# A two-layer decoder on eight cores: another order for the first transfers of the input queue

## The chip, the cores and the metric

The kernel runs on the 8 NeuronCores of one Trainium2 chip, four for each of the two batch elements. All eight run the same program on their own inputs; no core waits for another. The time is the device time in microseconds (us) of the slowest core. Every core has the engines PE (matmul), DVE, ACT and POOL, and SP, which here does nothing but issue transfers and wait on semaphores. SP has one DMA queue, which the core's 16 DMA engines serve together.

## The reference, cut to what matters

For each batch element (S = 1024 rows, D = 256 columns, T = 77 context rows, 16 heads of 16 columns):

```python
x = x + L0_xattn(layernorm(x), ctx)       # causal self-attention, cross-attention, feed-forward, three layer norms
x = x + L0_ffn(layernorm(x))              # one linear layer plus a low-rank term
x = x + L1_xattn(layernorm(x), ctx, ctx)  # masked cross-attention
x = x + L1_ffn(x)                         # gated causal attention over 8 experts, then a gated mixture of 8 experts

# inside L0_xattn, the first stage and the only one that the change touches:
q = einsum('bsd,hde->bhse', n, Wq1); k = ... Wk1; v = ... Wv1 + bv1
p = softmax(where(causal, q @ k.T / 4, -inf)); sa = p @ v
```

The weights in the first stage are Wq1, Wk1 and Wv1 (256 x 256 each) and the vector bv1.

## The kernel before, in words

Every core keeps its batch element in SBUF: X holds the 1024 rows as eight tiles of 128 rows, loaded in two chunks of four tiles.

The program opens like this. DVE takes the statistics of a chunk (L1893), POOL raises the variance to the power -1/2 (L2464), ACT normalizes (L1583), PE turns the tiles (L908) and ACT copies them out (L1593). Then thirteen projection steps follow (`project`). Steps 0 to 7 compute 512 columns of q or k each; steps 9 to 12 compute v. Step 0 needs chunk 0 alone, but PE turns the tiles of chunk 1 ahead of the matmuls of step 1, so steps 1 and later stand behind the second chunk of X. The first five steps run on their own; the other eight run between the maxima of the first group.

q and k are split into three bf16 parts (ACT L1628, L1633; DVE L1940, L1948). SP stores them to HBM (`store_parts`, tensor qk_parts) and loads them again as "packs" of four heads each (`load_pack`: ten DMAs, 1,536 KB), since the heads have to come to lie on other partitions. Four groups of four heads are worked off. For each group PE first computes all score rows and DVE takes their maxima (L2146, 32 reductions a group); "neg" turns the negated maxima (PE L1099), DVE splits them into three parts (L2157 to L2162), and SP writes them as three extra rows into the pack (L1516, here the "row transfer"). Only then may PE compute the scores that ACT exponentiates (L1672). The maxima of group 1 run at the end of group 0's turn, and so on. PE runs twelve idle matmuls just ahead of the first score, and eight ahead of the first maximum.

The order of the work on PE, ACT, DVE and POOL comes from one list (`attention_plan`), which all four walk through. SP's order is written out by hand. In the kernel before, SP issues every load of the first half of the kernel first: X, the weights wq1, wk1, wv1, the context, BC (fifteen vectors repeated on 128 partitions, 1,920 KB), wq2, wk2, wv2, small vectors, sims and gates, pick and future (which core owns which tiles, and its causal mask), wk3 and wv3, the masks, wt. Then come the stores and loads of the packs, and then the row transfer of group 0. All of these go into the same queue; each DMA raises a semaphore when it has landed, and an engine waits only on the semaphores of what it reads.

Of the kernel before, what the change touches and what calls it, by code (L numbers as in the profile page):

```python
# [21 lines left out]
ALU = mybir.AluOpType  # L22
ACT = mybir.ActivationFunctionType
AX = mybir.AxisListType

P = 128
# [7 lines left out]
B = 1  # L34
# [438 lines left out]
def build(nc, a, out):  # L473

    ctx = ExitStack()
    with ctx:
# [31 lines left out]
        def w6(n):  # L508
            return W6[:, n * KC * D:(n + 1) * KC * D].rearrange("p (k f) -> p k f", k=KC)
# [127 lines left out]
        def gate_part(n, w, i):  # L637
# [3 lines left out]
            if i >= TILES:  # L641
# [12 lines left out]
               for piece in (BC[:, 6:10, :].rearrange("p n f -> p (n f)"), region(13824, EXPERTS * HA))]  # L654
# [149 lines left out]
                 "bk3": 1, "sims": 2, "gates": 2, "wf1": 1, "wf2": 1, "wt": 1, "lora": 4, "w1": 1, "w2": 1,  # L804
                 "wq3": 1, "wk3": 1, "wv3": 1, "wqkv": 2, "wo": 1, "masks": 2, "own": 2}
        load_sem = {name: sem("ld_" + name) for name in loads}

        def load(eng, name, dst, src):
            eng.dma_start(dst, src).then_inc(load_sem[name], 16)
# [596 lines left out]
        def _(sp):  # L1406
            def wload(name, dst, key, pattern="(k p) f -> p k f", **kw):
                load(sp, name, dst, a[key].rearrange(pattern, **kw))

            xd = a["x"].rearrange("(i p) d -> p i d", p=P)  # L1410
            for k in range(CHUNKS):
                sp.dma_start(X[:, 4 * k:4 * k + 4, :], xd[:, 4 * k:4 * k + 4, :]).then_inc(x_in[k], 16)
                if k == 0:
                    wload("wq1", w6(0), "wq1", p=P)
                    wload("wk1", w6(1), "wk1", p=P)
            load(sp, "ctx", ctxT[:, :, :], a["ctxT"].rearrange("(k p) t -> p k t", p=P))
            wload("wv1", w6(2), "wv1", p=P)
            load(sp, "bc", BC[:, :, :], a["bcast"].rearrange("(o n) d -> o n d", o=1).broadcast_to([P, len(BCAST), D]))
            for n, name in enumerate(("wq2", "wk2", "wv2")):
                wload(name, w6(3 + n), name, p=P)  # L1420
            load(sp, "bf1", bf1c[:, :], a["bf1"])
            load(sp, "bq3", bq3c[:, :], a["bq3"])
            load(sp, "bk3", bk3c[:, :], a["bk3"])
            for n, name in enumerate(("sim1", "sim2")):
                load(sp, "sims", sims[:, n, :, :], a[name].rearrange("(k p) e -> p k e", p=P))
            for n, name in enumerate(("gates1", "gates2")):
                load(sp, "gates", gates[:, n, :],
                     a[name].rearrange("(o e) -> o e", o=1).broadcast_to([P, EXPERTS]))
            load(sp, "own", pick[:, :], a["pick"])
            load(sp, "own", future, a["future"])  # L1430
            for n, name in enumerate(("wk3", "wv3")):
                wload(name, W3[:, n, :, :], name, p=P)
            load(sp, "masks", MASKS, a["mask_st"].rearrange("(i p) t -> p i t", p=P))
            load(sp, "masks", MASKB,
                 a["mask_bt"].rearrange("(o b) t -> o b t", o=1).broadcast_to([P, B, T]))
            wload("wt", WEFF, "wt", p=P)

# [18 lines left out]
            def load_pack(n):  # L1456
                for w in range(2):
                    load_half_pack(n, w)
# [13 lines left out]
            for w in range(2):  # L1472
                store_parts(0, 1, w)
            for w in range(2):
                sp.wait_ge(parts_out[w], 32)
            load_pack(1)
            for v in range(2, 4):
                sp.wait_ge(parts_out[v], 16)
            load_pack(2)

            def send_queries(c):
# [92 lines left out]
        def _(act):  # L1574
# [66 lines left out]

            loaded(act, "gates")
            nc.scalar.activation(gates[:, :, :], gates[:, :, :], ACT.Exp, scale=-1.0).then_inc(sig_ready, 1)

            def evacuate_part(c, i):
# [11 lines left out]
            for op, n, *at in attention_plan():  # L1657
                if op == "project":
                    project(0, *at)
                elif op == "score":  # L1660
# [4 lines left out]
                    if step_exp == 0:  # L1665

                        act.wait_ge(own_ready, 1)
                    arrived(act, key)
# [188 lines left out]
        def _(dve):  # L1857
# [69 lines left out]

            loaded(dve, "bc")
            def project(b, step):
# [30 lines left out]
            def masks():  # L1960

                loaded(dve, "masks")
                for b in range(B):
# [4 lines left out]
                    v.tensor_scalar(keep, keep, 1.0, -BIG, ALU.subtract, ALU.mult).then_inc(hide_ready, 1)  # L1968

            loaded(dve, "sims")  # L1970
            v.tensor_tensor(simsq[:, :, :, :], sims[:, :, :, :], sims[:, :, :, :], ALU.mult).then_inc(sim_ready, 1)

# [165 lines left out]
            for op, n, *at in attention_plan():  # L2138
                if op == "project":
                    project(0, *at)  # L2140
                elif op == "max":
                    j, st = at
                    key = ("max", n, j, st)
                    bank = uses[key][0]
                    arrived(dve, key)
                    ins = v.tensor_reduce(negm[:, n % 2, TPB * j + st:TPB * j + st + 1],  # L2146
# [3 lines left out]
                elif op == "neg":  # L2150
# [3 lines left out]
                    if n >= 2:  # L2154
# [8 lines left out]
                                    ALU.subtract).then_inc(mparts_ready, 1)  # L2163
                    if n == 0:
                        arrived(dve, "simsum")
                        ins = v.tensor_copy(siminv[:, :, :], PS[:, 7, 0:2 * EXPERTS].rearrange("p (n e) -> p n e", n=2))
                        released(ins, "simsum")
                    elif n == 1:
                        unit_columns()
# [477 lines left out]
```

## Time and profile before

| what | value |
|---|---|
| median of 3 runs | 612.4 us (611.34 to 615.17) |
| profiled execution | 611.76 us, of which the slowest core's span is 610.0 us (core 2) |
| spans of the eight cores | 597.3 to 610.0 us, granted TensorE clock 0.835 to 0.854 of full speed |
| PE busy in the span | 486.9 us (80%) |
| DVE, ACT, POOL busy | 350.9, 233.9, 179.9 us |
| SP's queue | 29,888 packets, 34.28 MB |
| chain that ended last, by engine | PE 58%, DVE 20%, DMA 7%, issue 6%, ACT 5% |

Times in the views count from the first instruction of core 2. The span is 1.8 us shorter than the time of the same execution. A "busy" PE may run at half clock; the granted clock stands in the table of stretches, 1.00 for 2.4 GHz and 0.50 for 1.2 GHz. A DMA has two times: when SP issues it, and when its last part has landed, which the view of transfers gives as time from issue to landing.

### The profile page before, as it was taken

The numbers are of one execution on the slowest core, as the hardware profiler recorded it, in microseconds if no ns is written. First come the engines' busy times: TensorE is split into PE (matmuls) and PEld (weight loads), VectorE is DVE, ScalarE is ACT, GpSimd is POOL, SyncE is SP. The second block draws the span as 40 slices with busy tenths as digits, with TensorE's granted clock in tenths as the row PEclk, the third lists the DMA queues.
The fourth block names the chain that finished last, engine by engine and source line by source line (L and its number), as shares of the span: only waits on it lengthen the run. The fifth ranks groups of instructions, "written<-read, shape, count | busy, mean of one in ns | idle before, by whom it ended". The sixth has DMA issues, their size and how long they took to land.

```text
span 610.0 us, 7994 instructions; the slowest of 8 cores (597.3 to 610.0 us)
## 1 busy us (share of the span) xinstructions
PE 486.9 (80%) x2723; PEld 292.5 (48%) x2724; DVE 350.9 (58%) x782; ACT 233.9 (38%) x518; POOL 179.9 (29%) x269
## 2 busy tenths in 40 slices
PE   5717889989998855859979595387798898697698
PEld 2303534344342214234559493253334787585598
DVE  1315977777773557246274657362633598875355
ACT  2412005657666740514652614024355113102162
POOL 1840113232323315130381702280022015507110
PEclk9777959999998985865779789786955998999979
DMA  8782970080200044650000000917002500002000
GB/s 213 205 144 62 212 101 1 2 175 10 38 4 3 0 97 59 170 69 22 0 1 1 2 1 26 312 25 159 3 2 88 189 1 1 0 1 69 1 0 18
DMA packets 30214, 37.91 MB, mean 62 GB/s; under 512 B 10314, under 2 KB 24544, under 8 KB 29536
## 3 DMA queue, kind: packets, MB, share of 16 engines
q1 hardware_dynamic: 29888, 34.28, 25.4%
q0 software_dynamic: 288, 3.15, 1.4%
q8 instruction: 22, 0.36, 0.3%
q14 instruction: 16, 0.13, 0.1%
HBM read 30.33 MB, written 6.79 MB: 61 GB/s over the span
## 4 chain that ended last, share of the span: by engine, by line
PE 58%; DVE 20%; DMA 7%; issue 6%; ACT 5%; SPq 2%; POOL 1%; DVEq 0%; ACTq 0%
PE PS L883 53%; DVE ARENA L2146 3%; DMA ARENA<-xq_parts 2%; DMA X<-in_x 2%; ACT ARENA L1672 2%; DVE ARENA L2376 2%; DVE stats L1893 2%; DMA ARENA<-qk_parts 1%; PE PS L1068 1%; DVE H L1903 1%; DVE H L1911 1%; DVE H L1920 1%; SPq L867 1%; PE PS L1198 1%; DVE ARENA L2209 1%
## 5 line engine op out<-in xcount | busy, mean ns | idle before, releaser
L883 PE MATMUL PS<-ARENA 128*17 128x512 f32 (+12 forms) x840 | 145.6, 455 | 26.0 <-DMA ARENA<-qk_parts 15.3
L2146 DVE TENSOR_REDUCE ARENA<-PS 128x1 f32<-128x128 f32 (+7 forms) x128 | 90.2, 750 | 35.2 <-PE PS L883 34.4
L1672 ACT ACTIVATE ARENA<-PS 128x512 f32<-128x512 f32 (+3 forms) x192 | 82.2, 497 | 68.5 <-PE PS L883 67.7
L883 PEld LDWEIGHTS PS<-ARENA 128*17 128x17 f32 (+4 forms) x840 | 41.3, 100 | 99.8 <-issue 40.8
L2464 POOL TENSOR_TENSOR rstd<-var,halves 128x4 f32<-128x4 f32 (+1 forms) x17 | 18.2, 1070 | 176.9 <-DVE var L1898 100.1
L2491 POOL TENSOR_SCALAR_AFFINE_SELECT ARENA<-ARENA 128x128 f32<-128x128 f32 x128 | 36.6, 296 | 93.9 <-ACT ARENA L1672 91.6
L883 PE MATMUL PS<-ARENA,W 77*17 77x512 f32 (+2 forms) x152 | 47.7, 644 | 10.2 <-DMA ARENA<-W 6.9
L883 PE MATMUL PS<-WQKVP,TRR 128*128 128x512 f32 x144 | 48.0, 416 | 4.8 <-DVE ARENA L2376 4.8
L1583 ACT ACTIVATE H<-X,lean,rstd 128x256 f32<-128x256 f32 x32 | 16.7, 590 | 60.1 <-DVE lean L1888 60.1
L883 PE MATMUL PS<-W,ARENA 96*128 96x77 bf16 x256 | 22.0, 243 | 17.2 <-DMA ARENA<-xq_parts 12.7
L883 PEld LDWEIGHTS PS<-WQKVP,TRR 128*128 128x128 f32 x144 | 28.1, 199 | 11.6 <-DVE ARENA L2376 5.9
L883 PE MATMUL PS<-TR,W 128*128 128x512 f32 x48 | 30.7, 790 | 1.6 <-ACT TR L1679 0.9
L2376 DVE SCALAR_TENSOR_TENSOR ARENA<-PS,rw,ARENA 128x256 f32<-128x256 f32 x56 | 27.1, 484 | 5.5 <-PE PS L883 3.3
L883 PEld LDWEIGHTS PS<-ARENA,W 77*17 77x17 f32 (+2 forms) x152 | 13.6, 139 | 34.0 <-issue 26.6
L883 PEld LDWEIGHTS PS<-W,ARENA 96*128 96x128 bf16 x256 | 18.5, 126 | 23.5 <-issue 16.1
L883 PE MATMUL PS<-maskq,identb 128*128 128x128 bf16 x128 | 29.2, 234 | 0.0
L883 PE MATMUL PS<-WQKVP,TRL 128*128 128x512 f32 x64 | 26.2, 410 | 0.0
L1068 PE MATMUL PS<-ident,H 128*128 128x128 f32 x48 | 11.9, 382 | 17.9 <-ACT H L1583 13.6
L883 PE MATMUL PS<-WF2P,HT 128*128 128x256 f32 x192 | 25.4, 296 | 0.0
L883 PEld LDWEIGHTS PS<-WF2P,HT 128*128 128x128 f32 x192 | 24.8, 203 | 0.1
L1747 ACT ACTIVATE ARENA<-PS 77x512 f32<-77x512 f32 x32 | 18.4, 591 | 16.0 <-PE PS L883 16.0
L2480 POOL TENSOR_TENSOR HT<-ARENA,HT 128x512 fp32r<-128x512 f32 x16 | 22.4, 1428 | 6.2 <-ACT HT L1711 6.2
(275 smaller groups left out, 883.9 us busy)
## 6 DMA issues: line engine op xcount, KB each, us to landing
ARENA<-qk_parts SPq DMA_DIRECT2D x36, 128.0 KB, 7.4
ARENA<-in_w SPq DMA_DIRECT2D x2, 2048.0 KB, 11.4
ARENA<-in_wqkv POOLq DMA_DIRECT2D x2, 1536.0 KB, 11.2
ARENA<-in_wf SPq DMA_DIRECT2D x2, 1024.0 KB, 8.0
BC<-in_bcast SPq DMA_DIRECT2D x1, 1920.0 KB, 16.7
qk_parts<-ARENA SPq DMA_DIRECT2D x4, 384.0 KB, 6.1
ARENA<-qk_parts SPq DMA_DIRECT2D x4, 384.0 KB, 5.8
qk_parts<-ARENA SPq DMA_DIRECT2D x2, 768.0 KB, 3.9
```

The lines of the kernel that those rows point to most:

```text
L867: eng.dma_start(YPACK[c][g][ROWS + r:ROWS + r + 1, :, :].rearrange("o h (t s) -> o (h t) s", s=P), ymparts[32 * g:32 * g + 32, c % 2, r, : ...
L883: return nc.tensor.matmul(o, lhsT, rhs, start=start, stop=stop, **kw)
L1068: ins = nc.tensor.transpose(PS[:, bank, P * k:P * k + P], H[:, i, P * k:P * k + P], ident[:, :])
L1583: nc.scalar.activation(H[:, i, :], X[:, i, :], ACT.Identity, scale=rstd[:, i:i + 1], bias=lean[:, i:i + 1]).then_inc(plain_ready, 1)
L1672: ins = nc.scalar.activation(PROB[GRP * (step % 2) + j][:, 0:w], PS[:, uses[key][0], 0:w], ACT.Exp, scale=HD ** -0.5)
L1747: released(nc.scalar.activation(YPROB[GRP * (n % 2) + j], PS[0:T, uses[key][0], :], ACT.Exp, scale=HD ** -0.5), key)
L1893: ins = v.bn_stats(stats[:, i, :], src[:, i, :])
L2146: ins = v.tensor_reduce(negm[:, n % 2, TPB * j + st:TPB * j + st + 1], PS[:, bank:bank + 2, :].rearrange("p b s -> p (b s)")[:, 0:P * (st ...
L2376: ins = v.scalar_tensor_tensor(out=dst, in0=src, scalar=w, in1=dst, op0=ALU.mult, op1=ALU.add)
L2464: g.tensor_tensor(rstd[:, 4 * k:4 * k + w], var[:, 4 * k:4 * k + w], halves[:, 0:w], ALU.pow).then_inc(rstd_ready, 1)
L2480: g.tensor_tensor(HT[1][f], HTF[(FCH * c + f) % 3], HT[0][f].bitcast(F32), ALU.subtract).then_inc(ht_ready, 1)
L2491: g.affine_select(out=prob, in_=prob, compare_op=ALU.is_ge, fill=0.0, base=0, pattern=[[1, P]], channel_multiplier=-1).then_inc(cleared, 1)
```

## The change

SP's order is written anew. Both chunks of X come first, then wq1, wk1, wv1, then only the first vector of BC (bv1, 128 KB). The stores and the load of pack 0 follow at once. pick, future, sims and gates are issued after the stores of the second half of q and k, ahead of pack 1. The context, wk2, wv2, wq2 and the other fourteen vectors of BC (1,792 KB) stand between pack 1 and pack 2. wk3, wv3, three small vectors, the masks and wt stand between pack 2 and the row transfer of group 0. No byte is added or dropped; BC goes in two DMAs in place of one.

Three waits move with it. DVE waits for bv1 at its first projection step, and for the rest of BC after the split of group 0's maxima. The squares of sims (one DVE instruction) move from after the fifth projection step to before the 25th maximum of group 0, with their wait. ACT's exponential of gates moves to just ahead of the first softmax exponential, with its wait. PE's and POOL's instructions keep their order.

```diff
             for k in range(CHUNKS):
                 sp.dma_start(X[:, 4 * k:4 * k + 4, :], xd[:, 4 * k:4 * k + 4, :]).then_inc(x_in[k], 16)
-                if k == 0:
-                    wload("wq1", w6(0), "wq1", p=P)
-                    wload("wk1", w6(1), "wk1", p=P)
-            load(sp, "ctx", ctxT[:, :, :], a["ctxT"].rearrange("(k p) t -> p k t", p=P))
+            wload("wq1", w6(0), "wq1", p=P)
+            wload("wk1", w6(1), "wk1", p=P)
             wload("wv1", w6(2), "wv1", p=P)
-            load(sp, "bc", BC[:, :, :], a["bcast"].rearrange("(o n) d -> o n d", o=1).broadcast_to([P, len(BCAST), D]))
...
+            load(sp, "bv1", *vectors(0, 1))
...
             for w in range(2):
                 store_parts(0, 1, w)
+            own_loads()
             for w in range(2):
                 sp.wait_ge(parts_out[w], 32)
             load_pack(1)
+            context_loads()
             for v in range(2, 4):
                 sp.wait_ge(parts_out[v], 16)
             load_pack(2)
+            later_loads()
...
-            loaded(act, "gates")
-            nc.scalar.activation(gates[:, :, :], gates[:, :, :], ACT.Exp, scale=-1.0).then_inc(sig_ready, 1)
...
-            loaded(dve, "bc")
+            loaded(dve, "bv1")
...
                     if n == 0:
+                        loaded(dve, "bc")
                         arrived(dve, "simsum")
```

SP at the start of the program, before:

```order
L1412 DMA X<-in_x 128x4x256
L809 DMA W6<-in_wq1 128x2x256
L809 DMA W6<-in_wk1 128x2x256
L1412 DMA X<-in_x 128x4x256
L809 DMA ctxT<-in_ctxT 128x2x77
L809 DMA W6<-in_wv1 128x2x256
L809 DMA BC<-in_bcast 128x3840
```

and now, down to the first store (L1477) of the q and k parts:

```order
L1417 DMA X<-in_x 128x4x256 x2
L809 DMA W6<-in_wq1 128x2x256
L809 DMA W6<-in_wk1 128x2x256
L809 DMA W6<-in_wv1 128x2x256
L809 DMA BC<-in_bcast 128x256
L1477 DMA qk_parts<-ARENA 64x3072 x2
```

The second chunk of X moves ahead of two weights, and eighteen loads that stood between wv1 and the first store are gone from there.

SP between the load of pack 1 (the last three rows of it and of pack 2 are L1440 to L1454 before) and the row transfer of group 0 (L1516, with that of group 1 behind it), before:

```order
L1440 DMA ARENA<-qk_parts 48x4x1024
L1443 DMA ARENA<-qk_parts 16x4x1024 x3
L1454 DMA ARENA<-qk_parts 16x4x1024 x6
L1516 DMA ARENA<-ARENA 1x32x128 x6
L1440 DMA ARENA<-qk_parts 48x4x1024
```

and now, from pack 2 (L1454 to L1468) to the row transfer (L1533):

```order
L1454 DMA ARENA<-qk_parts 48x4x1024
L1457 DMA ARENA<-qk_parts 16x4x1024 x3
L1468 DMA ARENA<-qk_parts 16x4x1024 x6
L809 DMA ARENA<-in_wk3 128x2x256
L809 DMA ARENA<-in_wv3 128x2x256
L809 DMA bk3c<-in_bk3 128x2
L809 DMA bf1c<-in_bf1 128x8
L809 DMA bq3c<-in_bq3 128x2
L809 DMA ARENA<-in_mask_st 128x8x77
L809 DMA ARENA<-in_mask_bt 128x77
L809 DMA WEFF<-in_wt 128x2x256
L1533 DMA ARENA<-ARENA 1x32x128 x6
```

Eight loads now stand between pack 2 and the row transfer, in the same queue; six more (pick to gates) stand ahead of pack 1, and five (the context to BC) between pack 1 and pack 2.

DVE after the maxima of group 0, with the waits, now (L2173 to L2178 are the split that the row transfer sends; siminv is the sum of squares of sims):

```order
L2173 CAST ARENA<-PS 32x128 [waits bank_full2]
L2174 TENSOR_TENSOR ARENA<-PS,ARENA 32x128 [waits dve_chain]
L2177 CAST ARENA<-ARENA 32x128 [waits bank_free2]
L2178 TENSOR_TENSOR ARENA<-ARENA 32x128 [waits dve_chain]
L2183 COPY siminv<-PS 128x16 [waits bank_full7,ld_bc]
L2162 TENSOR_REDUCE ARENA<-PS 128x1 [waits bank_full0]
```

The wait for the vectors (ld_bc) stands behind the split and ahead of the maxima of group 1 that follow it; before, it stood at the first projection step.

## Rows read from the trace of the kernel before

**Rows 1.** Chain of waits, core 2: start us, us, what.

```profile
2.35 12.71 DMA X<-in_x
...
40.77 7.69 DMA ARENA<-qk_parts
```

**Rows 2.** Timeline of PE: start, us, line, op, operands, count, idle before and releaser.

```profile
13.72 3.36 PE L883 MATMUL PS<-TR,W 128*128 128x512 f32 x4 [0.67 <-ACT TR L1593]
...
21.29 1.12 PE L908 MATMUL PS<-ident,H 128*128 128x128 f32 x4 [1.22 <-ACT TR L1593]
22.20 9.32 PE L883 MATMUL PS<-TR,W 128*128 128x512 f32 x16
...
82.53 0.31 PE L883 MATMUL PS<-ARENA 96*128 96x128 bf16 x1
...
89.60 3.77 PE L883 MATMUL PS<-identb 128*128 128x512 bf16 x12
93.21 0.66 PE L883 MATMUL PS<-ARENA 99*128 99x512 bf16 x3
```

**Rows 3.** Timeline of SP's queue, issues, same columns.

```profile
1.84 0.47 SPq L809 DMA_DIRECT2D W<-in_wk  x1
2.35 0.47 SPq L1412 DMA_DIRECT2D X<-in_x  x1
...
4.00 1.81 SPq L809 DMA_DIRECT2D BC<-in_bcast  x1
...
23.47 0.74 SPq L809 DMA_DIRECT2D WEFF<-in_wt  x1
```

**Rows 4.** Transfers by short windows: issues, KB each, us from issue to landing.

```profile
BC<-in_bcast SPq DMA_DIRECT2D x1, 1920.0 KB, 16.7
X<-in_x SPq DMA_DIRECT2D x1, 512.0 KB, 12.7
W<-in_wk SPq DMA_DIRECT2D x1, 256.0 KB, 6.6
...
WEFF<-in_wt SPq DMA_DIRECT2D x1, 256.0 KB, 7.1
```

**Rows 5.** Last two DMAs of pack 1, then of group 0's row transfer: issues, landing.

```profile
L1454 SPq DMA_DIRECT2D ARENA<-qk_parts x2: 426/897/1368, 68.0 to 68.5; - x2
...
DMA to landing us min/median/max: 8.9/9.5/10.1
...
L1516 SPq DMA_DIRECT2D ARENA<-ARENA x2: 589/1114/1640, 85.8 to 86.5; - x2
...
DMA to landing us min/median/max: 2.9/3.0/3.1
```

**Rows 6.** Stretches of core 2: busy us of each engine, PE clock, DMA share, GB/s.

```profile
core 2: us, PE busy (x) PEld busy (x) DVE busy (x) ACT busy (x) POOL busy (x), PEclk, DMA share, GB/s
12.50:15.00 2.50, 1.83 (x6) 1.04 (x6) 0.00 (x0) 0.71 (x3) 0.00 (x0) 0.63 0.89 349
20.00:30.00 10.00, 8.78 (x18) 4.26 (x18) 3.24 (x5) 4.61 (x12) 9.82 (x5) 0.66 0.77 183
48.50:54.10 5.60, 5.59 (x13) 2.35 (x14) 1.58 (x3) 0.68 (x2) 0.00 (x0) 0.50 0.14 57
63.10:88.10 25.00, 21.53 (x102) 12.44 (x101) 21.73 (x39) 0.00 (x0) 4.41 (x3) 0.73 1.00 163
91.70:110.00 18.30, 17.93 (x135) 8.78 (x133) 13.10 (x24) 11.35 (x32) 5.67 (x20) 1.00 0.01 2
```

**Rows 7.** Timeline of DVE, columns as in Rows 2.

```profile
71.44 5.88 DVE L2146 TENSOR_REDUCE ARENA<-PS 128x1 f32<-128x128 f32 x9
...
85.63 0.17 DVE L2166 COPY siminv<-PS 128x16 f32<-128x16 f32 x1 [0.45 <-PE PS L883]
```

**Rows 8.** Timeline of POOL, the masks from pick and future.

```profile
29.94 5.17 POOL L2564 TENSOR_SCALAR pickid<-ident,pick 128x128 f32<-128x128 f32 x8
35.09 2.76 POOL L2565 TENSOR_SCALAR futureb<-ARENA 128x1024 bf16<-128x1024 f32 x1
```

More of the change, by code:

```diff
@@ L804, in build @@
                  "bk3": 1, "sims": 2, "gates": 2, "wf1": 1, "wf2": 1, "wt": 1, "lora": 4, "w1": 1, "w2": 1,
-                 "wq3": 1, "wk3": 1, "wv3": 1, "wqkv": 2, "wo": 1, "masks": 2, "own": 2}
+                 "bv1": 1, "wq3": 1, "wk3": 1, "wv3": 1, "wqkv": 2, "wo": 1, "masks": 2, "own": 2}
         load_sem = {name: sem("ld_" + name) for name in loads}
@@ L1410, in _, with vectors @@
             xd = a["x"].rearrange("(i p) d -> p i d", p=P)
+            def vectors(lo, hi):
+                src = a["bcast"][lo:hi].rearrange("(o n) d -> o n d", o=1)
+                return BC[:, lo:hi, :], src.broadcast_to([P, hi - lo, D])
             for k in range(CHUNKS):
                 sp.dma_start(X[:, 4 * k:4 * k + 4, :], xd[:, 4 * k:4 * k + 4, :]).then_inc(x_in[k], 16)
-                if k == 0:
-                    wload("wq1", w6(0), "wq1", p=P)
-                    wload("wk1", w6(1), "wk1", p=P)
@@ L1416, in _ @@
-            load(sp, "ctx", ctxT[:, :, :], a["ctxT"].rearrange("(k p) t -> p k t", p=P))
+            wload("wq1", w6(0), "wq1", p=P)
+            wload("wk1", w6(1), "wk1", p=P)
             wload("wv1", w6(2), "wv1", p=P)
-            load(sp, "bc", BC[:, :, :], a["bcast"].rearrange("(o n) d -> o n d", o=1).broadcast_to([P, len(BCAST), D]))
-            for n, name in enumerate(("wq2", "wk2", "wv2")):
-                wload(name, w6(3 + n), name, p=P)
-            load(sp, "bf1", bf1c[:, :], a["bf1"])
@@ L1422, in _ @@
[L1422 to L1436, printed above, removed]
+            load(sp, "bv1", *vectors(0, 1))
+            def own_loads():
+                load(sp, "own", pick[:, :], a["pick"])
+                load(sp, "own", future, a["future"])
+                for n, name in enumerate(("sim1", "sim2")):
+                    load(sp, "sims", sims[:, n, :, :], a[name].rearrange("(k p) e -> p k e", p=P))
+                for n, name in enumerate(("gates1", "gates2")):
+                    load(sp, "gates", gates[:, n, :],
+                         a[name].rearrange("(o e) -> o e", o=1).broadcast_to([P, EXPERTS]))
@@ new lines, in context_loads, with later_loads @@
+            def context_loads():
+                load(sp, "ctx", ctxT[:, :, :], a["ctxT"].rearrange("(k p) t -> p k t", p=P))
+                for n, name in ((4, "wk2"), (5, "wv2"), (3, "wq2")):
+                    wload(name, w6(n), name, p=P)
+                load(sp, "bc", *vectors(1, len(BCAST)))
+            def later_loads():
+                for n, name in enumerate(("wk3", "wv3")):
+                    wload(name, W3[:, n, :, :], name, p=P)
+                load(sp, "bk3", bk3c[:, :], a["bk3"])
+                load(sp, "bf1", bf1c[:, :], a["bf1"])
+                load(sp, "bq3", bq3c[:, :], a["bq3"])
+                load(sp, "masks", MASKS, a["mask_st"].rearrange("(i p) t -> p i t", p=P))
+                load(sp, "masks", MASKB,
+                     a["mask_bt"].rearrange("(o b) t -> o b t", o=1).broadcast_to([P, B, T]))
+                wload("wt", WEFF, "wt", p=P)
@@ L1665, in _ @@
                     if step_exp == 0:
+                        loaded(act, "gates")
+                        nc.scalar.activation(gates[:, :, :], gates[:, :, :], ACT.Exp, scale=-1.0).then_inc(sig_ready, 1)
                         act.wait_ge(own_ready, 1)
@@ L1968, in masks @@
                     v.tensor_scalar(keep, keep, 1.0, -BIG, ALU.subtract, ALU.mult).then_inc(hide_ready, 1)
-            loaded(dve, "sims")
-            v.tensor_tensor(simsq[:, :, :, :], sims[:, :, :, :], sims[:, :, :, :], ALU.mult).then_inc(sim_ready, 1)
             def unit_columns():
@@ L2144, in _ @@
                     bank = uses[key][0]
+                    if (n, j, st) == (0, GRP - 1, ROW_ORDER[0]):
+                        loaded(dve, "sims")
+                        v.tensor_tensor(simsq[:, :, :, :], sims[:, :, :, :], sims[:, :, :, :], ALU.mult).then_inc(sim_ready, 1)
                     arrived(dve, key)
```

## The prediction, made blind

> **What bounds the kernel now.** I read the chain of waits first, for the opening alone, since every edit lies in the first 100 us. It shows the opening hanging on two waits for transfers: the second chunk of X, issued at 2.35 and 12.71 us on its way, and the last load of pack 0, 7.69 us from 40.77 [rows 1]. Then PE's timeline, for where each wait bites: step 0 of the projections runs from 13.72 to 17.08, but steps 1 to 4 start only at 22.20, behind the turns of the second chunk; the first maximum of group 1 is at 82.53; the twelve idle matmuls end at 93.37 and the first scores begin at 93.21, with no idle time between them [rows 2]. So the scores of group 0 do not wait for a transfer now; PE itself is what comes last there. From 91.7 to 110 PE is busy 17.93 of 18.30 us at full clock [rows 6]: from the first score on, a delay of PE is a delay of the kernel, and whatever moves the first score moves all that follows.
>
> Last, the transfers. On core 2 they land in the order of their issue: X's second chunk at 2.35 + 12.7 = 15.05, BC at 4.00 + 16.7 = 20.7, wt, the last of the early loads, at 23.47 + 7.1 = 30.6 [rows 3, 4]. The last load of pack 1 lands at 68.5 + 10.1 = 78.6, and the last part of the row transfer at 86.5 + 2.9 = 89.4 [rows 5]. Between 63.1 and 88.1 the DMA engines are busy all the time (share 1.00, 163 GB/s) [rows 6]: packs 1 and 2 alone fill the queue there. Between the early loads and the first store they have nothing to do.
>
> **The change, part by part.**
>
> *X's second chunk moves ahead of two weights: a gain at the start.* It takes the place in the queue that wk1 had (1,024 KB up to and with it), and wk1 landed at 1.84 + 6.6 = 8.4 [rows 3, 4]. The chain from that landing to step 1 took 22.20 - 15.05 = 7.15 us, so step 1 could start at 15.6. But step 0 then comes last: it ends at 17.08, and two pairs of turns follow, about 0.9 and 1.12 us [rows 2], which gives 19.1. Gain: 22.2 - 19.1 = **3.1 us**. Bounds: nothing, if wq1 in the late place of the second chunk (15.05) delays step 0 and the DMA engines that lagged there lag again; 5.7 us, if besides the sixteen records of steps 1 to 4 all run at full clock (9.32 us now; half of step 0's 0.84 us each, so 6.7). I take 3.1, the one that is read from waits alone. The first store waits for the parts of steps 2 and 3, so pack 0 and all behind it move up by the same 3.1.
>
> *Nineteen loads move into the busy stretch: a loss at the first score.* Their bytes follow from the shapes in the order's rows: BC 1,792 KB, six weights 1,536, future 512, masks 346.5, context 77, small ones 34; 4,297.5 KB together. In the trace of before they passed between the landing of X's second chunk and that of wt, with wv1 and bv1 (384 KB) among them: 30.6 - 15.05 = 15.5 us for 4,681.5 KB, so **14.2 us** is their share. The bounds: at the best rate of the early stretch, 349 GB/s, 12.6 us; at the poorest, 183 GB/s with a share of 0.77, so 238 GB/s if busy, 18.5 us [rows 6]. I take 14.2, as it is these very loads.
>
> None of the nineteen is free any more, for there is no gap in the queue: all of them stand in it ahead of group 0's row transfer. It landed at 89.4; it now lands at 89.4 + 14.2 = 103.6 by the old clock of the program. PE was ready at 93.2, so 3.8 us of the 14.2 are covered and **10.4 us** are not. While it waits nothing else can run: the score is next on PE, ACT waits for it, and DVE has only the maxima of group 1 left.
>
> By the Trainium skill, "DMA: Bandwidth & Descriptors", section Specifications, 435 GB/s is the ceiling of the fabric; an estimate from it is 10.1 us for the 4.40 MB, and the sum below would come out 4.1 us lower. The same page, section Queues, rings and completion order, says that each DMA engine takes the descriptors of a ring in order; the landings above agree.
>
> *The clock behind the wait.* Now the idle matmuls bring PE warm into the first score. With some 8 us of waiting behind them it comes in cold, as it does at the first maximum today: after the idle time that ends at 48.5 the granted clock is 0.50 for 5.6 us [rows 6]. In a stretch where PE is the bound this costs between nothing (if the waits of the new order keep it warm) and half of 5.6 us, 2.8. I take **2.0**, nearer the upper end, since PE is 98% busy there.
>
> *What is late next, and what stays hidden.* Times by the old clock less 3.1. The six loads ahead of pack 1 are 540 KB, 1.8 us; its last load lands at 78.6 + 1.8 - 3.1 = 77.3, and its first use is at 82.53 - 3.1 = 79.4: still in time, by 2 us in place of 4. Context and BC, 2,637 KB or 8.7 us, land at 86.0; DVE asks for them at 85.63 - 3.1 = 82.5 [rows 7] and stands for 3.5 us ahead of the last few maxima of group 1. That delay ends long before the rows arrive, so it costs nothing in this sum, but would decide if the rows were early. The six loads themselves land one pack ahead of 77.3, at 163 GB/s 9.6 us, so about 67.7. sims are needed at the 25th maximum, the last of the nine from 71.44 to 77.32 [rows 7], about 73.5 then. The masks on POOL, 5.17 + 2.76 us [rows 8], start about 67.7 in place of 29.94 and end about 75.6, ahead of the first exponential. The waits for bv1 and gates end ahead of the work they guard. The issues on SP are the same number, and the queue is never empty while it issues.
>
> **The sum.** -3.1 + 10.4 + 2.0 = +9.3 us. On the profiled execution of 611.76 us this is 621.1. That execution is 0.6 us below the median of 612.4, which I leave aside. One per cent, 6.1 us, is about what a measurement of this kernel can tell from no change.
>
> **The rivals.**
>
> *Faster: the packs leave room for the loads.* The queue moves 163 GB/s while the packs pass and 349 at its best [rows 6]. If the engines there wait more than they move, the nineteen loads could go along beside the packs for next to nothing; the wait at the score and DVE's wait for BC vanish, and the start decides alone: -3.1 to -5.7 us, about 607. It decides if the nineteen cost under 3.8 us in all, so that the rows land before 90.1 in the new program. For it: the gap between the two rates. Against: the share of 1.00, and landings that keep the order of issue, so that no load passes a pack. Chance 0.08.
>
> *About the same: the loads go faster than in the opening.* The best rate (12.6 us) leaves 8.8 uncovered; with the full gain at the start (5.7) and PE kept warm this is +3.1, 614.9. By the skill's ceiling, named above, it would be 3.6 lower still. For it: part of the early stretch was slowed by SP's own pauses. Against: all eight cores load at once, then as now. Chance 0.20.
>
> *The second chunk doesn't come earlier.* The lag at X's second chunk is one of the DMA engines, not of the order; then the start gives nothing: 611.76 + 10.4 + 2.0 = 624.2. For it: wk1, just ahead of it, landed 6.6 us earlier. Against: less is in the queue behind it now. Chance 0.12.
>
> My forecast, with the first score waiting for the rows: 0.60. Slower than 1% therefore 0.72 with the third rival; within 1% 0.20; faster 0.08.
>
> **Time and range.** 621. Up to 627: the dear end of the loads' price (18.5 us, +4.3) with part of the gain at the start. Down to 612: the second rival, and half of the way to the first.
>
> **What would show it.** In the changed profile: X's second chunk lands near 8 us and steps 1 to 4 begin near 19; the last pack 1 load lands near 77; the transfers stay at a share near 1 until about 99; PE has an idle stretch of 5 to 8 us right behind its twelve idle matmuls, released by the row transfer, first scores about 100 to 101 with the clock at 0.50. It would be wrong if the first score stood at 93 or earlier, if the row transfer landed ahead of the loads issued before it, or if the stretch behind the first score, 516.8 us of the span now, changed its length by more than 3 us.

## The result, and the profile of the changed kernel

The changed kernel takes **620.07 us** (median of 4 runs, 619.11 to 621.63) against 613.78 for the kernel before beside it (4 runs): a ratio of 1.0118, 95% interval 1.007 to 1.0167. In a second comparison it was 1.0132 (1.0083 to 1.0181). The profiled execution took 619.85 us, the span of its slowest core, now core 0, is 618.1. The forecast was 621.

Which core is slowest changes from run to run, so most figures below are means over the eight cores of a profiled execution, and for the whole time the mean of the cores' spans over all runs that the comparison uses. Executions in which the cores of one die ran slower at a lower clock are left out of the ratios and of these means. By that measure the kernel before takes 604.0 us (its profiled execution; 603.8 to 604.1 over the later comparisons), the changed one 612.6 in the first comparison and 612.1 in the second: 8.0 to 8.6 more.

| mean of 8 cores, us | before | changed | changed, second profile |
|---|---|---|---|
| X's second chunk landed | 12.1 | 8.4 | 8.2 |
| steps 1 to 4 begin / end | 19.5 / 27.6 | 17.1 / 24.2 | 17.3 / 24.4 |
| pack 0 landed | 44.4 | 40.3 | 40.4 |
| last store of group 0 and 1 landed | 63.8 | 58.7 | 58.4 |
| pack 1 / pack 2 landed | 74.1 / 83.1 | 73.1 / 90.0 | 72.5 / 89.5 |
| rows of group 0 issued / landed | 80.5 / 85.0 | 90.2 / 94.6 | 89.7 / 94.1 |
| idle matmuls end | 89.0 | 88.8 | 87.5 |
| first exponential | 89.3 | 95.3 | 94.9 |
| from there to the end | 514.7 | 518.6 | 516.9 |

So 4.1 us were won ahead of pack 0, 10.1 lost between pack 0 and the first exponential (44.9 before, 55.0 now), and some 2 to 4 behind it.

The chain that ended last, slowest core (start us, us, what). It answers to [rows 1]:

```profile
0.80 5.35 DMA X<-in_x
...
35.28 7.25 DMA ARENA<-qk_parts
...
79.65 3.12 SPq L809
82.81 1.13 SPq L809
83.98 6.54 SPq L809
...
92.30 2.70 DMA ARENA<-ARENA
95.05 11.20 PE PS L883 x49
```

X is still on it, but with its first chunk. From 56 us on the chain is a row of SP's issues, one after the other: the loads that were moved, and between them those of packs 1 and 2. It ends in the row transfer. PE's timeline, which answers to [rows 2]:

```profile
13.43 3.75 PE L883 MATMUL PS<-TR,W 128*128 128x512 f32 x4 [0.66 <-ACT TR L1610]
16.98 2.27 PE L908 MATMUL PS<-ident,H 128*128 128x128 f32 x8
19.04 7.11 PE L883 MATMUL PS<-TR,W 128*128 128x512 f32 x16
...
82.59 0.39 PE L883 MATMUL PS<-ARENA 96*128 96x256 bf16 x1 [2.00 <-DVE ARENA L2162]
...
84.31 4.31 PE L883 MATMUL PS<-identb 128*128 128x512 bf16 x12
95.05 1.14 PE L883 MATMUL PS<-ARENA 99*128 99x512 bf16 x3 [6.43 <-DMA ARENA<-ARENA]
```

Two things are new: 6.43 us of waiting behind the idle matmuls, released by the row transfer, and the first three scores, which take 1.14 us where they took 0.66 before. The idle 2.00 us at 82.59 comes from DVE, which itself waited for BC. DVE's timeline, to be laid beside [rows 7]:

```profile
78.08 0.28 DVE L2178 TENSOR_TENSOR ARENA<-ARENA 32x128 bf16<-32x128 f32 x1
81.23 0.17 DVE L2183 COPY siminv<-PS 128x16 f32<-128x16 f32 x1 [2.87 <-DMA BC<-in_bcast]
```

The first of these two lines makes the last part of the rows, so they were ready to be sent at 78.36. SP's queue, to be laid beside the issues in [rows 3, 5], shows when they were:

```profile
75.37 2.21 SPq L809 DMA_DIRECT2D ARENA<-in_wv  x1
...
83.98 6.54 SPq L809 DMA_DIRECT2D ARENA<-in_mask_bt  x1
90.56 0.44 SPq L809 DMA_DIRECT2D WEFF<-in_wt  x1
91.04 1.85 SPq L1533 DMA_DIRECT2D ARENA<-ARENA  x3
```

At 91.04, 12.7 us later: SP was still in the issues of the loads ahead, and that of one mask alone took 6.54 us. The stretches of core 0, which answer to [rows 6] (busy us of each engine, PE's granted clock, DMA share, GB/s):

```profile
11.30:26.40 15.10, 13.72 (x34) 6.53 (x35) 4.86 (x9) 9.05 (x21) 12.54 (x6) 0.77 0.00 0
44.30:54.30 10.00, 8.57 (x29) 3.51 (x27) 7.32 (x12) 3.86 (x7) 0.00 (x0) 0.89 0.00 0
60.00:94.50 34.50, 23.25 (x102) 11.72 (x100) 21.00 (x37) 0.21 (x1) 12.63 (x12) 0.70 0.99 219
94.50:102.00 7.50, 6.95 (x29) 4.50 (x29) 3.23 (x6) 3.94 (x12) 2.03 (x7) 0.50 0.00 1
```

The DMA engines do nothing from 11.3 to 26.4 and from 44.3 to 54.3. From 60 us on their share is 0.99 on the mean until the rows are in, but at first there is still room:

```profile
60.00:62.00 2.00, 2.00 (x13) 1.68 (x12) 2.00 (x4) 0.00 (x0) 0.00 (x0) 1.00 0.79 222
62.00:64.00 2.00, 2.00 (x13) 1.51 (x12) 1.70 (x4) 0.00 (x0) 0.00 (x0) 1.00 0.50 99
64.00:66.00 2.00, 1.80 (x12) 0.93 (x10) 1.69 (x5) 0.21 (x1) 1.97 (x4) 1.00 1.08 200
```

Here the six loads ahead of pack 1 pass, and half of the engines' time goes unused; shares above 1 later on hide this in the mean. Behind the first score PE has the lower of its two clocks, 0.50, for 7.5 us, where it had 1.00 before.

### The profile page after: what moved, and what is told of

It reads as the page before. It is cut to its first block, busy times and chain, and to the rows that moved or that the text cites. A ratio compares the mean times of both kernels' runs of the same rounds, so it can differ in the third digit from the quotient of the medians.

```text
span 618.1 us, 7997 instructions; the slowest of 8 cores (608.9 to 618.1 us)
## 1 busy us (share of the span) xinstructions
PE 483.5 (78%) x2724; PEld 290.8 (47%) x2724; DVE 350.3 (57%) x782; ACT 233.7 (38%) x518; POOL 179.7 (29%) x269
## 3 DMA queue, kind: packets, MB, share of 16 engines
q1 hardware_dynamic: 30032, 34.28, 24.4%
## 4 chain that ended last, share of the span: by engine, by line
PE 53%; DVE 21%; issue 7%; SPq 7%; DMA 5%; ACT 5%; POOL 1%; DVEq 0%; ACTq 0%
PE PS L883 48%; SPq L809 3%; DVE ARENA L2393 2%; ACT ARENA L1688 2%; DVE ARENA L2162 2%; SPq L1468 2%; DVE stats L1909 1%; DVE H L1919 1%; DVE H L1936 1%; DMA ARENA<-qk_parts 1%; DVE H L1927 1%; PE PS L1068 1%; DMA ARENA<-xq_parts 1%; SPq L867 1%; PE PS L1311 1%
## 5 line engine op out<-in xcount | busy, mean ns | idle before, releaser
L883 PE MATMUL PS<-ARENA 128*17 128x512 f32 (+12 forms) x840 | 147.1, 457 | 34.2 <-DMA ARENA<-qk_parts 14.7
L1688 ACT ACTIVATE ARENA<-PS 128x512 f32<-128x512 f32 (+3 forms) x192 | 82.5, 496 | 68.9 <-PE PS L883 68.2
L883 PE MATMUL PS<-ARENA,W 77*17 77x512 f32 (+2 forms) x152 | 45.7, 631 | 9.0 <-DMA ARENA<-W 5.7
L883 PE MATMUL PS<-W,ARENA 96*128 96x77 bf16 x256 | 23.3, 250 | 16.4 <-DMA ARENA<-xq_parts 11.6
L883 PE MATMUL PS<-TR,W 128*128 128x512 f32 x48 | 28.5, 740 | 1.6 <-ACT TR L1695 0.9
L883 PE MATMUL PS<-HIDE,identb 128*128 128x308 bf16 x32 | 12.4, 389 | 17.6 <-issue 17.0
L2334 DVE TENSOR_REDUCE ynegm<-PS 128x8 f32<-128x616 f32 x16 | 12.7, 800 | 23.7 <-PE PS L883 23.5
```

What stands on the lines that cost most here:

```text
L883: return nc.tensor.matmul(o, lhsT, rhs, start=start, stop=stop, **kw)
L1688: ins = nc.scalar.activation(PROB[GRP * (step % 2) + j][:, 0:w], PS[:, uses[key][0], 0:w], ACT.Exp, scale=HD ** -0.5)
L2334: released(v.tensor_reduce(out, PS[:, bank:bank + 2, 0:GRP * T].rearrange("p m (h t) -> p m h t", h=GRP), AX.X, ALU.max, negate=True), key)
```

## The experiments

In the table each run has the ratio of its time to that of the kernel before on the same chip, with its interval; the mean span over the runs compared (604.0 us for the kernel before, 603.8 to 604.1 by chip); and from its profile the means of the cores.

| run | ratio | mean span | pack 0 | rows landed | first exponential |
|---|---|---|---|---|---|
| changed kernel again | 1.0132 (1.0083 to 1.0181) | 612.1 | 40.4 | 94.1 | 94.9 |
| last loads behind the rows | 1.0064 (1.0036 to 1.0093) | 606.5 | 40.4 | 89.6 | 90.2 |
| context loads early | 0.9985 (0.995 to 1.0019) | 602.6 | 41.0 | 88.0 | 88.6 |
| rows sent by ACT | 1.0001 (0.9964 to 1.0037) | 604.2 | 40.5 | 88.0 | 89.1 |
| 40 idle matmuls | 1.0135 (1.0083 to 1.0186) | 610.8 | 40.7 | 94.5 | 95.5 |
| the same again | 1.0106 (1.005 to 1.0162) | 609.7 | 41.0 | 94.4 | 95.4 |
| only X first | 0.9972 (0.9943 to 1.0001) | 602.4 | 43.1 | 83.1 | 88.2 |
| X first, tail of loads out | 0.995 (0.9925 to 0.9975) | 600.1 | 41.0 | 81.8 | 86.3 |
| gaps filled | 0.993 (0.9903 to 0.9957) | 600.5 | 40.4 | 81.9 | 86.7 |
| the same again | 0.9969 (0.9936 to 1.0002) | 600.9 | 40.5 | 81.9 | 86.1 |
| gaps filled, no idle matmuls | 0.9929 (0.9897 to 0.996) | 598.8 | 40.5 | 81.1 | 82.5 |

### Is it the loads ahead of the rows?

The last eight loads behind the rows of group 0:

```diff
             load_pack(2)
-            later_loads()
...
                                  mparts[:, n % 2, r, :]).then_inc(mrows_in[n % SLOTS], 16)
+                if n == 0:
+                    later_loads()
```

> The changed kernel, with its last eight loads (wk3, wv3, three small vectors, the two masks, wt; about 1,120 KB) issued behind the row transfer of group 0 in place of ahead of it. Theory (transfers land in the order of issue, and the first score waits for the rows): on the mean of the cores the rows landed at 94.6 us, 4.6 us behind the last load of pack 2 (90.0); they now land about 4 us earlier, near 90.6, the first exponential follows by 4, and the time falls by about 4, to 616. PE still waits some 3 us behind its idle matmuls. Rival (what holds the first score is DVE's wait for BC, or pack 1 that lands late): neither is touched, so 620. Rival (the packs leave room, and loads pass beside them): rows land near 94 as before, 620.

The rows landed at 89.6, 4.7 us earlier than the mean of the two profiles of the changed kernel, and the mean span fell by 5.6 to 6.1. The theory holds; neither rival does. SP issued the rows at 76.9 here, yet they landed only behind pack 2 (89.0), so here it is the place in the queue that counts and not the moment of issue. What was not expected stands in PE's and DVE's timelines of its slowest core:

```profile
84.82 0.40 PE L883 MATMUL PS<-ARENA 96*128 96x256 bf16 x1 [4.54 <-DVE ARENA L2163]
...
86.54 4.90 PE L883 MATMUL PS<-identb 128*128 128x512 bf16 x12
92.24 0.66 PE L883 MATMUL PS<-ARENA 99*128 99x512 bf16 x3 [0.80 <-DMA ARENA<-ARENA]
```

```profile
83.46 0.17 DVE L2184 COPY siminv<-PS 128x16 f32<-128x16 f32 x1 [5.40 <-DMA BC<-in_bcast]
```

With the rows earlier the wait for BC begins to show: DVE stands 5.40 us, PE 4.54 behind it, the idle matmuls end at 91.4, and only 0.80 us are left to wait for the rows. PE then comes in warm.

The context loads alone put back into the opening:

```diff
             load(sp, "bv1", *vectors(0, 1))
+            context_loads()
...
             load_pack(1)
-            context_loads()
```

> The changed kernel, with the context loads alone (ctxT, wk2, wv2, wq2, rest of BC: 2,637 KB) put back into the opening, right behind bv1. Theory (the price goes by bytes ahead of the rows, 14.7 us for 4,297 KB): rows 9.0 us earlier, 94.6 to about 85.6 on the mean of the cores, under the end of the idle matmuls (about 88), so the first exponential near 88 and PE warm; time near 609. The last eight loads, still ahead of the rows, then cost nothing. Rival (small loads such as the masks are dear out of proportion, the big ones cheap): rows at 89 or later, 613 or more.

The rows landed at 88.0, 6.3 us earlier and not 9.0; the time fell all the same to that of the kernel before (0.9985). So the price does not go by bytes alone: 2,637 KB of context loads were worth 6.3 us, 2.4 for each MB, and the last eight loads 4.7 us for 1,120 KB, 4.2 for each MB. The last store landed 1.0 us later in this run than in the changed kernel (59.6); counted from there the two are worth 7.4 and 4.5 us, 2.8 and 4.0 for each MB. The rival had this right in its direction, and the time wrong. The rows still stand behind the last eight loads (wt lands at 87.5, the rows at 88.0). On the slowest core PE waits 6.02 us for them, on the mean about 2:

```profile
80.11 3.59 PE L883 MATMUL PS<-identb 128*128 128x512 bf16 x12
89.72 1.14 PE L883 MATMUL PS<-ARENA 99*128 99x512 bf16 x3 [6.02 <-DMA ARENA<-ARENA]
```

The rows sent by ACT, in the changed kernel, all loads as they are (send_max_rows holds the three lines that SP loses, with the engine as its argument):

```diff
-                for r in range(3):
-                    sp.dma_start(PACKQ[n % SLOTS][ROWS + r:ROWS + r + 1, :, :].rearrange("o j (t s) -> o (j t) s", s=P),
-                                 mparts[:, n % 2, r, :]).then_inc(mrows_in[n % SLOTS], 16)
+                if n > 0:
+                    send_max_rows(sp, n)
...
+                        act.wait_ge(mparts_ready, 1)
+                        send_max_rows(act, 0)
                         act.wait_ge(own_ready, 1)
```

> The changed kernel, with group 0's row transfer issued by ACT, on a queue of its own, in place of SP; the loads stay as they are. In the run with the last loads behind the rows SP issued the rows at 76.9 us, in the changed kernel at 90.2, since SP stood in its issues ahead of them (means of the cores). Theory (the rows are late because they stand behind the loads in one queue, not because of the bytes): ACT issues near 77 to 79, the rows land some 5 us later, about 83, far ahead of wt (94); the first exponential comes behind the idle matmuls, near 89, PE warm, time as before the change or 2 us under it, 609 to 612. Rival (the DMA engines are full of packs and loads, and a second queue gets no earlier turn): rows near 90 or later, first exponential 91 to 95, 616 to 620.

Three DMAs of 8 KB on another engine's queue take the whole loss away: ratio 1.0001. They were issued at 77.4 in place of 90.0 and landed at 88.0, on the mean just ahead of the end of the idle matmuls (88.3), though on two of the eight cores, 0 and 2, PE still waited for them. The gain at the start does not come back with this: DVE waits 3.6 us for BC (mean), which holds up the last maxima and the idle matmuls behind them (with the context loads and BC early they ended at 86.0). The rows did not land at 83, as the theory had it, nor at 90, as the rival had it. Its queues and transfers on core 0 (transfers: issues, KB each, median us from issue to landing):

```profile
80.57 2.33 ACTq L1408 DMA_DIRECT2D ARENA<-ARENA  x3
```

```profile
84.37 7.67 SPq L809 DMA_DIRECT2D ARENA<-in_mask_bt  x1
92.09 0.43 SPq L809 DMA_DIRECT2D WEFF<-in_wt  x1
```

```profile
q1 hardware_dynamic: 1318, 1.98, 96.7%
q10 hardware_dynamic: 144, 0.02, 2.3%
...
ARENA<-ARENA ACTq DMA_DIRECT2D x3, 8.0 KB, 10.1
```

The rows have a queue of their own (q10) and pass SP's loads, of which wt landed at 96.2 there. Yet they took 10.1 us for 8 KB, where they took 2.7 in the changed kernel; the engines they share were full meanwhile (share 0.99 from 80.5 to 90.7). By the Trainium skill, "DMA: Bandwidth & Descriptors", section Issuing engines are not separate DMA queues, starting DMAs on several engines saves only the time on the sequencer, which is usually small relative to the DMA itself. This run differs from that: the time on SP's sequencer was 12.6 us (90.0 to 77.4), more than the 10.1 us of the DMA. Nor was it all that was saved, since the rows issued by SP at 76.9 landed at 89.6 with eight loads fewer ahead of them, and here at 88.0 with all of them there. The same page of the Trainium skill, section Queues, rings and completion order, has each DMA engine take turns between the rows of queues it has work for; 10.1 us, neither at once nor at the end, agrees with that.

### Is it the cold clock?

40 idle matmuls in place of 12, which fill the wait for the rows:

```diff
-                            busy(12, 4)
+                            busy(40, 4)
```

> The changed kernel, with 40 idle matmuls in place of 12 ahead of the first score, which fill PE's wait for the rows. The rows land as before at 94.6 (mean of the cores). Theory (the stretch behind the first score is longer since PE comes in cold): granted clock 1.00 at the first scores, the way from the first score to ACT's first copy back from 16.8 to about 12.5 us, time lower by 2 (the prediction's term) to 4 (what the stretch behind the first exponential grew by), 616 to 618. Rival (that stretch grew because loads that land late, wt, the masks or BC, hold DVE or POOL later on): no change, 620. Below nothing: if the idle matmuls outlast the wait, up to 1 us of the gain is lost.

Its first comparison, made apart from the changed kernel's, could not tell 1.0135 from 1.0118, so both were run again beside each other:

> The changed kernel once more, beside the run with 40 idle matmuls on the same chip, so that the two can be told apart by medians: 619 to 620 if the kernel before stands at 611 to 612 there.

> The run with 40 idle matmuls once more, beside the changed kernel on the same chip. In its profile the stretch behind the first exponential was 514.0 us on the mean of the cores, 4.6 under the changed kernel's 518.6, yet its median (618.85) stood only 1.2 under that of the changed kernel, taken on another chip. Theory (cold clock worth 4 us): 3 to 4.6 us under the changed kernel of this call. Rival (the prediction's 2.0): 2. Rival (the slowest core sets the time and has its own reasons, or the profile was a good draw): 0 to 1.

The medians were 619.66 and 616.94, a difference of 2.7 with intervals that overlap (1.0132 and 1.0106). The mean spans are steadier: six executions of the changed kernel lie between 611.3 and 613.0, mean 612.1, six of this one between 608.9 and 611.3, mean 609.7. That is 2.3 less; 610.8 of its first comparison would make it 1.3. The clock did what was meant (stretches of the slowest core, second run, columns as above):

```profile
85.60:95.60 10.00, 10.00 (x42) 4.24 (x40) 1.02 (x2) 0.00 (x0) 0.22 (x1) 0.86 0.92 182
95.60:110.00 14.40, 14.03 (x115) 7.39 (x117) 11.49 (x22) 9.93 (x29) 5.08 (x18) 1.00 0.00 1
```

So coming in cold costs about 2 us (1.3 to 2.3), and the 3.9 us that the stretch behind the first exponential had grown by in the first profile (514.7 to 518.6) was partly the scatter of single executions. Two profiles of the same kernel, the one that fills the gaps, have 512.8 and 516.5 there.

### Where does the gain at the start come from?

The kernel before, with X's second chunk ahead of wq1 and wk1 and nothing else:

```diff
             for k in range(CHUNKS):
                 sp.dma_start(X[:, 4 * k:4 * k + 4, :], xd[:, 4 * k:4 * k + 4, :]).then_inc(x_in[k], 16)
-                if k == 0:
-                    wload("wq1", w6(0), "wq1", p=P)
-                    wload("wk1", w6(1), "wk1", p=P)
+            wload("wq1", w6(0), "wq1", p=P)
+            wload("wk1", w6(1), "wk1", p=P)
```

> The kernel before, with one edit alone: X's second chunk is issued ahead of wq1 and wk1. Theory (the start is a gain of its own, and it reaches the first score): the second chunk lands near 8.4 in place of 12.1 (mean of the cores), pack 0 about 4 us earlier, the rows of group 0 near 81 and ahead of the idle matmuls, first exponential near 85.5 in place of 89.3; time lower by 3 to 4, 608 to 610. By the prediction's own figure 3.1. Rival (the engines of the transfers lag at the start whatever the order, and the gain in the changed kernel came from the loads that left the opening): second chunk near 12, no change, 612 to 613. Rival (wq1 and wk1 behind the chunk hold up step 0): no gain, 612 or more.

The chunk landed at 8.3 and steps 1 to 4 ended at 25.0, 2.6 us earlier, but pack 0 landed only 1.3 earlier and the first exponential came 1.1 earlier. Both the theory's 3 to 4 and the rival with no change missed. Core 2, where the steps ended early, shows why (SP's queue, then transfers issued in the same microseconds):

```profile
21.88 0.58 SPq L809 DMA_DIRECT2D ARENA<-in_mask_bt  x1
22.50 0.71 SPq L809 DMA_DIRECT2D WEFF<-in_wt  x1
24.14 0.97 SPq L1462 DMA_DIRECT2D qk_parts<-ARENA  x1
```

```profile
qk_parts<-ARENA SPq DMA_DIRECT2D x1, 384.0 KB, 6.9
WEFF<-in_wt SPq DMA_DIRECT2D x1, 256.0 KB, 7.5
```

wt lands at 22.50 + 7.5 = 30.0, and the first store, issued at 24.14, at 31.0: it lands right behind the tail of the early loads. In the changed kernel, with an empty queue, the first store took 3.6 us on the mean (24.4 to 28.0), here 5.1 (25.9 to 31.0). This was put to the test by taking that tail away:

```diff
-            for n, name in enumerate(("wk3", "wv3")):
-                wload(name, W3[:, n, :, :], name, p=P)
-            load(sp, "masks", MASKS, a["mask_st"].rearrange("(i p) t -> p i t", p=P))
-            load(sp, "masks", MASKB,
-                 a["mask_bt"].rearrange("(o b) t -> o b t", o=1).broadcast_to([P, B, T]))
-            wload("wt", WEFF, "wt", p=P)
...
             for w in range(2):
                 store_parts(0, 0, w, GRP * HD, P)
+            for n, name in enumerate(("wk3", "wv3")):
+                wload(name, W3[:, n, :, :], name, p=P)
...
+            wload("wt", WEFF, "wt", p=P)
```

> The kernel before with X's second chunk first, and with the last loads of its opening (wk3, wv3, the two masks, wt; 1,114 KB) put behind the second pair of stores, where the queue stands empty from 44 to 54 us. With the chunk alone moved, steps 1 to 4 end 2.6 us earlier (25.0, mean of the cores) but pack 0 lands only 1.3 us earlier (43.1): the early loads land until 29.5 and the first store lands at 31.0. Theory (the first store stands in the queue behind the tail of the early loads, so the chunk's gain needs the tail gone): early loads end near 26, pack 0 near 41, first exponential near 86 to 87, 607 to 608. Rival (pack 0 is held by something else, the store and the load themselves): pack 0 near 43, 610.

The loads ahead of the first store had landed at 24.4, pack 0 landed at 41.0, the first exponential came at 86.3, ratio 0.995 (mean span 3.7 under the kernel before, against 1.6 with the chunk alone). The theory holds.

### A version that beats both

The order of the changed kernel at the start, with the other loads put where its queue was empty:

```diff
             load(sp, "bv1", *vectors(0, 1))
+            own_loads()
+            context_loads()
...
                 store_parts(0, 0, w, GRP * HD, P)
+            later_loads()
...
                 store_parts(0, 1, w)
-            own_loads()
...
             load_pack(1)
-            context_loads()
...
             load_pack(2)
-            later_loads()
```

> The changed kernel's order at the start, with the other loads put where its queue stood empty: the own loads and the context loads (3,177 KB) right behind bv1 (queue idle from 11 to 26 us on core 0), the last eight loads (1,120 KB) behind the second pair of stores (idle from 44 to 54). Theory: they take 10.5 and 4 us there, nothing stands ahead of packs 1 and 2 or of the rows, and both losses go: rows of group 0 near 81, first exponential near 85.5, PE warm, time that of the start gain alone, 608 to 609. Rival (loads slow what they pass wherever they stand, here the store and load of pack 0): pack 0 later by up to 4 us, 612. Rival (the loss in the changed kernel lies elsewhere than in the place of the loads): 618 or more.

> The kernel that fills the gaps once more, beside the one without idle matmuls on the same chip: 607 to 608 if the kernel before stands at 611 there, ratio 0.993.

Pack 0 lands as in the changed kernel (40.4), so the loads cost nothing in the gap, and the rows land at 81.9. Ratios 0.993 and 0.9969, mean spans 3.5 and 3.0 us under the kernel before: a gain of about half a per cent, of which only the first interval is clear of 1. In it PE is again what comes last, and the twelve idle matmuls stand in its way (PE's timeline, slowest core):

```profile
85.79 5.08 PE L883 MATMUL PS<-identb 128*128 128x512 bf16 x12
90.71 0.66 PE L883 MATMUL PS<-ARENA 99*128 99x512 bf16 x3
```

```diff
-                            busy(12, 4)
+                            busy(0, 4)
```

> The kernel that fills the gaps of the queue, without the 12 idle matmuls ahead of the first score. The rows land there at 81.9 and the idle matmuls stand from 81.8 to 86.4 (means of the cores): they cost 4.6 us and buy a first score at full clock. Theory (the cold clock costs some 2 to 3 us behind the first score, as the medians of the run with 40 idle matmuls show, 2.7): first exponential near 82.5, the stretch behind it 2 to 3 us longer, time 1.6 to 2.6 under that of the kernel that fills the gaps. By the 3.9 that the stretch of the changed kernel grew by: 0.5 under it. Rival (the idle matmuls pay for themselves): no change or slower.

```profile
79.00:85.70 6.70, 5.50 (x23) 3.22 (x23) 5.00 (x11) 0.00 (x0) 2.93 (x1) 0.50 0.34 45
85.70:92.70 7.00, 7.00 (x31) 4.51 (x29) 4.23 (x8) 3.93 (x12) 2.00 (x7) 0.50 0.02 4
92.70:110.00 17.30, 16.86 (x132) 7.16 (x131) 12.98 (x23) 10.39 (x27) 4.79 (x18) 0.97 0.01 1
```

Its stretches show the first scores at 0.50 for 7 us, right behind the last maxima at 0.50. The first exponential comes 3.6 us earlier than in the run beside it (86.1), the mean span is 2.0 lower (600.9 to 598.8): the other 1.6 us are lost behind it, which fits the cold clock. Both ends of the expected gain (0.5 and 2.6) hold the measured one; the medians alone, 0.9929 against 0.9969, do not separate the two kernels. It is the fastest by the mean span.

## Why the prediction came out, point by point

**The start, 3.1 us.** Measured 4.1 at pack 0, mean of the cores. On core 2, on which it was worked out, it was 7.5 (48.5 to 41.0), beyond the upper bound of 5.7. The wait itself was sized well: steps 1 to 4 began at 18.6 on core 2, where 19.1 was forecast. Then they ran faster, and their end moved by 5.8 us, about the upper bound; the rest came behind them, 1.3 of it in the load of pack 0. Core 2 also had its second chunk later than any other core (15.1 us, mean 12.1) in the one profile there is of the kernel before. The size was fair; the cause was only part of it. The prediction put the whole gain down to the chunk's place. Alone that place gives 1.1 us at the first exponential; the rest needs the early loads out of the way of the first store, which this change did as well.

**The loads, 14.2 us in the queue and 10.4 uncovered.** From the landing of the last store to that of the rows it was 21.2 us before and 35.9 now, 14.7 more; from pack 0 to the first exponential 10.1 more. The order of issue held: the rows landed last, and all edits that took loads from ahead of them brought them forward. That each load costs by its bytes did not hold. The six loads ahead of pack 1 were put at 1.8 us; from the last store to pack 1 it was 10.3 us and is 14.4, so 4.1. For 1.5 to 2.0 us of that stretch the DMA engines stand idle (mean of the cores, two profiles, added up from the packets), against less than 0.1 before; the share of 0.50 above is a piece of it. SP now issues pack 1 4.8 us behind the last store, in place of 0.1, and what passes meanwhile is mostly small rows (546 of 623 packets under 512 B from 62 to 64 on core 0). Which of the two leaves the engines idle no run separates. That the total came out is luck in part. It was read from these very loads as they had passed together, but on core 2, with its late second chunk; the same reading on the means of the cores (29.9 - 12.1 = 17.8 us from that chunk to wt) gives 16.3 and not 14.2.

**The cold clock, 2.0 us.** Measured twice, with more idle matmuls and with none: 1.3 to 2.3 and 1.6 us. The clock stood at 0.50 as foretold. One sign that the prediction had set for being wrong did show: the stretch behind the first score was to change by no more than 3 us, and on core 2 it went from 516.8 to 520.4. The mark was badly chosen, though: on the means of the cores one profile of the changed kernel exceeds it (3.9, from the first exponential) and another does not (2.2), and two profiles of one kernel differ by 3.7.

**What is late next.** The wait of DVE for BC was put at 3.5 us; it was 2.87 on core 0, 4.30 on core 2, and 4.8 and 3.6 on the mean of the two profiles. It was called hidden, but decisive if the rows were early, and with the last loads behind the rows it showed. Pack 1 was to land at 77.3 on core 2 and landed at 73.2; the first score was to start at 100 to 101 and started at 95.05 on core 0 and at 96.4 on core 2. Both came some 4 us earlier, by about as much as core 2's start gained beyond the 3.1. The masks on POOL, which were to end at 75.6, ended at 71.5 [rows 8]:

```profile
64.03 4.69 POOL L2581 TENSOR_SCALAR pickid<-ident,pick 128x128 f32<-128x128 f32 x8 [39.75 <-DMA ARENA<-in_future]
68.69 2.77 POOL L2582 TENSOR_SCALAR futureb<-ARENA 128x1024 bf16<-128x1024 f32 x1
```

**The issues on SP, called free.** This step missed. They are the same number, but the rows, ready at 78.36, were issued at 91.04; and the queue, said to be never empty while SP issues, ran short of work ahead of pack 1. The first did not change the sum, since behind the loads in one queue the rows would have landed late either way (issued at 76.9, they landed at 89.6 behind pack 2). It is why a second queue, with which 6.3 us come back, was not seen as a cure. The trace of the kernel before had a warning, the issue of a load of 1 KB in the opening (core 2, SP's queue):

```profile
11.35 6.29 SPq L809 DMA_DIRECT2D bk3c<-in_bk  x1
```

**The rivals.** The packs left no room: share 0.99 until the rows. The loads did not go at the best rate of the opening (14.7 and not 12.6 us). The second chunk came earlier. One sum in the second rival is off: with the prediction's own estimate of 10.1 us for the loads in place of 12.6 its time falls by 2.5 us and not by 3.6; no range or chance is worked out from it.

**The sum.** +9.3 on 611.76 is a ratio of 1.0152; measured 1.0118 and 1.0132, both intervals hold it. In mean spans it was 8.0 to 8.6: -4.1, +10.1, and about 2. On core 2 alone it was -7.5, +10.9 and +3.3, so that the larger gain at the start took away from the total. That 621 and 620.07 lie so close is luck in part: the kernel before stood at 613.78 in that comparison, so the difference was 6.3 us and not 9.3.

## What to carry to other kernels

A load that is moved out of a crowded opening must be given a place where the queue is empty, not only one ahead of its own use: here two gaps of 15 and 10 us stood open while the same loads, put between the packs, held up three small DMAs of 8 KB on which everything waited. The price of moving a transfer is the delay of what then stands behind it in the same queue. The price of leaving it is the delay of the store that stands behind it now. Look at both, and at the time that the issuing engine itself needs. For small differences, lay the means of all cores over several runs side by side, since a single profile's stretch scatters by more than the effect.

## What was not expected of the hardware

- An issue on SP is not always short. That of one mask of 38.5 KB took 0.58 us in the opening of the kernel with only X first (core 2, above), 6.54 us in the changed kernel and 7.67 us with the rows sent by ACT, where the engines were full; SP's other issues there took 0.4 to 3.1 us. In the kernel before, a load of 1 KB took 6.29 us to issue while BC and other loads passed. That the instruction waits for room in the queue is the reading that fits, but no run here changes the room alone.
- In a stretch of full engines a transfer of 8 KB took 10.1 us on a queue of its own, and 10.6 us (mean of the cores) on SP's queue when it was issued early, behind pack 2. The 2.7 us of the changed kernel belong to an issue that came late, 0.5 us behind that of wt.
- Idle matmuls ahead of a score did not pay where nothing was waited for: 3.6 us of them bought back some 1.6 us of the cold clock.
